# Head sums as accumulating float32 transposes, and three instead of five weight units decoded ahead of the first turn

### Which function is being tuned?

```python
q = rotary(x @ Wq.T + bq); k = rotary(x @ Wk.T + bk); v = x @ Wv.T + bv   # 16 query heads, 8 key heads, D = 32
qp = features(q); kp = features(k)            # sin and cos of normalised projections
kv = einsum('bhsf,bhsd->bsfd', kp, v)         # summed over the heads of one token
att = einsum('bhsf,bsfd->bhsd', qp, kv) @ Wo.T + bo
x = layernorm(x + att)
gate, up = x @ Wg.T, x @ Wu.T                 # Wg, Wu, Wd: 4-bit codes times block scales, MLP_DIM = 4096
x = layernorm(x + (gelu(gate) * up) @ Wd.T)
```

### Which lines change?

`sum_heads` marks its 128 matmuls as transposes (`is_transpose=True`), still accumulating over the 8 key heads. Three units instead of five are decoded ahead of turn 0, and turns 0 and 1 now have one unit each; from turn 2 on the plan of units is the same. In ScalarE's list `narrow` and `whi` of units 3 and 4 are gone; in VectorE's list `dq` and `wlo` of units 3 and 4 are gone, `dq 2` stands behind `keep_low 1` and no longer ahead of `wlo 1`, and `wlo 2` stands behind `add 3`.

```diff
--- before.py
+++ after.py
@@ -1023,7 +1023,7 @@
                         last = nc.tensor.matmul(
                             row_bank[rt].rearrange("p (k h j) -> p k h j", k=KT, h=KT)[:, :, h, :],
                             prod[half][:, quarter * KT + h, g, :, :].rearrange("p t d -> p (t d)"), ident,
-                            start=(g == 0), stop=(g == KV_HEADS - 1))
+                            start=(g == 0), stop=(g == KV_HEADS - 1), is_transpose=True)
                 last.then_inc(sum_ready, 1)
 
             def project_o(rt):
@@ -1110,8 +1110,8 @@
                  ("square", 4), ("square", 5), ("narrow", 1), ("root", 1)] + [("wo_split", k) for k in range(KT)] + [("sine", 4),
                  ("sine", 5), ("rescore", 4), ("turned", 0), ("sine", 6), ("rescore", 5), ("sine", 7),
                  ("turned", 1), ("narrow", 2), ("table", ACT.Sqrt), ("spread", 0), ("spread", 1), ("deviation", 0),
-                 ("x1", 0), ("x1", 1), ("whi", 1), ("turned", 2), ("keep_high", 0), ("keep_high", 1), ("narrow", 3), ("whi", 2),
-                 ("narrow", 4), ("turned", 3), ("whi", 3), ("whi", 4), ("spread", 2)])
+                 ("x1", 0), ("x1", 1), ("whi", 1), ("turned", 2), ("keep_high", 0), ("keep_high", 1), ("whi", 2),
+                 ("turned", 3), ("spread", 2)])
 SCALAR_EARLY = {}
 SCALAR_MIDDLE = {0: [("spread", 3), ("deviation", 1)]}
 SCALAR_BETWEEN = {0: [("x1", 2), ("x1", 3)], 1: [("keep_high", 2), ("keep_high", 3)], LAST - 2: [("spread", 4), ("spread", 5)]}
@@ -1124,8 +1124,8 @@
                  ("product", 6), ("product", 7), ("norm_inverse", 1),
                  ("norm", 2), ("dif", 4), ("dif", 5), ("dif", 6), ("dif", 7), ("scores", 4), ("scores", 5),
                  ("turned_low", 0), ("scores", 6), ("product", 10), ("scores", 7), ("turned_low", 1), ("product", 11), ("product", 14),
-                 ("product", 15), ("add", 0), ("add", 1), ("wlo", 0), ("ln", 0), ("dq", 1), ("dq", 2), ("wlo", 1), ("keep_low", 0),
-                 ("keep_low", 1), ("dq", 3), ("wlo", 2), ("dq", 4), ("add", 2), ("wlo", 3), ("add", 3), ("wlo", 4), ("ln", 1)])
+                 ("product", 15), ("add", 0), ("add", 1), ("wlo", 0), ("ln", 0), ("dq", 1), ("wlo", 1), ("keep_low", 0),
+                 ("keep_low", 1), ("dq", 2), ("add", 2), ("add", 3), ("wlo", 2), ("ln", 1)])
 VECTOR_EARLY = {2: [("keep_low", 2), ("keep_low", 3)], LAST - 2: [("add_ffn", 0)], LAST - 1: [("seed", 0)],
                 LAST: [("step", S_VAR), ("shift", 0), ("last_rows", 0)]}
 VECTOR_BETWEEN = {LAST - 1: [("step", S_VAR64)]}
@@ -1140,11 +1140,11 @@
 
 
 
-FIRST_UNITS = 5
+FIRST_UNITS = 3
 UNIT_PLAN = {}
 for _turn in range(LAST):
     _next = FIRST_UNITS + sum(len(v) for v in UNIT_PLAN.values())
-    _count = 2 if _turn >= NT + FIRST_HALVES and (_turn % 2 == 1 or _turn == 3 * CHUNKS) else 0 if _turn < 2 else 1
+    _count = 2 if _turn >= NT + FIRST_HALVES and (_turn % 2 == 1 or _turn == 3 * CHUNKS) else 1
     UNIT_PLAN[_turn] = tuple(range(_next, min(_next + _count, ALL_UNITS)))
 
 ROW_SHAPE = (BATCH, TT, HEADS // TT, QUARTERS, SEQ // HEADS // QUARTERS, HID)
```

### What did one profiled run look like?

The page is one execution under the profiler, slowest core; times in us unless marked ns, Lnnn a source line. Parts: engine busy times, 40 slices in busy tenths (PEclk is TensorE's granted clock), DMA queues, the critical chain, the costliest instruction groups (busy, mean ns, idle before and its releaser), DMA issues.

```text
span 347.8 us, 5258 instructions; the slowest of 8 cores (346.5 to 347.8 us)
## 1 busy us (share of the span) xinstructions
PE 335.3 (96%) x1886; PEld 190.0 (55%) x1886; DVE 309.6 (89%) x626; ACT 192.1 (55%) x306; POOL 33.9 (10%) x24
## 2 busy tenths in 40 slices
PE   5999999999999999999999999999999999989992
PEld 1349589698776444444444444444444444567760
DVE  0779999899789999999999999999989999997575
ACT  2556896674764465364455456354555455544355
POOL 0500796601000000000000000000000000000000
PEclk9899999999999999999999999999999999999997
DMA  7994010013114323332332332233234313310003
GB/s 181 312 271 144 1 33 2 0 62 121 32 32 122 121 73 115 115 123 66 117 121 64 119 122 85 99 121 91 92 122 109 133 62 121 122 32 2 0 2 121
DMA packets 17545, 32.86 MB, mean 94 GB/s; under 512 B 1904, under 2 KB 2288, under 8 KB 17392
## 3 DMA queue, kind: packets, MB, share of 16 engines
q1 hardware_dynamic: 16944, 31.48, 29.1%
q10 hardware_dynamic: 576, 1.05, 0.9%
HBM read 31.48 MB, written 1.05 MB: 94 GB/s over the span
## 4 chain that ended last, share of the span: by engine, by line
PE 90%; DVE 4%; DMA 2%; issue 2%; ACT 1%
PE bank L1055 46%; PE bank L1065 22%; PE bank L1023 8%; PE bank L944 4%; PE bank L1004 3%; PE bank L1040 3%; DMA zone_a<-wqkv 2%; PE bank L976 2%; PE bank L964 2%; PE bank L953 1%; DVE weights L855 1%; PE bank L1048 1%; DVE zone_c L902 1%; DVE zone_d L872 0%; DVE zone_c L893 0%
## 5 line engine op out<-in xcount | busy, mean ns | idle before, releaser
L1055 PE MATMUL bank<-x_transposed,zone_a 128*128 128x512 f16 (+1 forms) x384 | 65.0, 326 | 0.9 <-DVE zone_c L906 0.9
L1055 PE MATMUL bank<-x_transposed,weights 128*128 128x512 f16 (+1 forms) x360 | 64.6, 336 | 0.0
L855 DVE SCALAR_TENSOR_TENSOR weights<-fp_bits,scale_ring 128x1024 f32<-128x1024 fp8e5 x48 | 59.3, 1235 | 0.2
L1055 PEld LDWEIGHTS bank<-x_transposed,zone_a 128*128 128x128 f16 x384 | 37.5, 98 | 27.9 <-issue 1.8
L1055 PEld LDWEIGHTS bank<-x_transposed,weights 128*128 128x128 f16 x360 | 35.1, 98 | 28.2 <-issue 0.8
L513 ACT ACTIVATE zone_c<-bank 128x512 f32<-128x512 f32 (+1 forms) x39 | 20.0, 513 | 42.0 <-PE bank L1055 41.8
L1055 PE MATMUL bank<-x_transposed,zone_b 128*128 128x512 f16 x192 | 42.7, 379 | 0.0
L559 ACT ACTIVATE zone_d<-zone_c 128x512 f16<-128x512 f32 (+1 forms) x39 | 21.5, 551 | 36.9 <-DVE zone_c L906 36.9
L493 ACT ACTIVATE codes<-code_ring 128x512 uint8<-128x512 uint8 x48 | 29.8, 621 | 7.5 <-DMA code_ring<-codes 2.9
L1065 PE MATMUL bank<-zone_a,zone_d 128*128 128x512 f16 x144 | 33.5, 379 | 0.0
L1065 PE MATMUL bank<-weights,zone_d 128*128 128x512 f16 x144 | 33.5, 379 | 0.0
(11 more groups left out here) (115 smaller groups left out, 462.2 us busy)
## 6 DMA issues: line engine op xcount, KB each, us to landing
code_ring<-codes SPq DMA_DIRECT2D x48, 256.0 KB, 3.2
scale_ring<-scales SPq DMA_DIRECT2D x48, 256.0 KB, 2.9
zone_a<-wqkv ACTq DMA_DIRECT2D x4, 256.0 KB, 9.2
zone_a<-xblk SPq DMA_DIRECT2D x4, 256.0 KB, 8.8
zone_a<-wqkv SPq DMA_DIRECT2D x4, 256.0 KB, 12.0
rows<-x_rows SPq DMA_DIRECT2D x1, 1024.0 KB, 15.5
wo_rows<-wo SPq DMA_DIRECT2D x1, 1024.0 KB, 18.1
out<-rows SPq DMA_DIRECT2D x4, 256.0 KB, 2.0
```

Source lines behind the costliest of these rows:

```text
L855: nc.vector.scalar_tensor_tensor(by_nibble(two(W32, u, UW)), by_nibble(two(BITS, u, UW).bitcast(F8)), FP4_BITS * FFN_SCALE, two(SCL, u, UC ...
L1055: last = nc.tensor.matmul(ps[:, lo:hi], hidden_weight(c, m, kt, a, nt), xt[:, h, kt, lo:hi], start=(kt == 0 and a + h == 0), stop=(kt == K ...
```

### How long did it take before?

| | |
|---|---|
| time of the profiled execution | 349.85 us |
| its span on the slowest core | 347.8 us (346.5 to 347.8 over the cores) |
| all three runs | 349.04, 378.08, 375.14 us (median 375.14) |
| TensorE (PE) busy | 335.3 us, 96% |
| VectorE (DVE) busy | 309.6 us, 89% |
| ScalarE (ACT) busy | 192.1 us, 55% |
| GpSimd (POOL) busy | 33.9 us, 10% |
| share of L1023 in the chain that ended last | 8% |
| shares of L1055 and L1065 in it | 46% and 22% |

### Did it help?

Run time went up by 0.96%.

The changed kernel is 1.0% slower: the ratio of its time to that of the kernel before is 1.0096, with a 95% interval from 1.0064 to 1.0128, or 3.4 us of about 350. Where no core's mean granted clock was near 0.91, it took 353.84 and 354.43 us and the kernel before 349.04 and 350.32 us, while the medians over all executions (367.14 and 374.98 us) and the profiled execution after the change (367.18 us, with cores 6 and 7 near 0.91) include other executions and are not compared. The plain means of these four times lie 4.5 us (1.3%) apart, at the upper end of the interval, so the size of the loss is less certain than its sign.

What follows compares the result with a forecast made beforehand. The prediction took TensorE to bound the stretch from the head sums to the first turns; -2.7 + 6.8 - 1.5, less 0.4, gave 2.2 us on 349.85, about 352; it forecast 351.5 us, range 346 to 355.5.

Steps and rivals of the forecast that it cites:

- A sum halves, 14 us over four: TensorE's head sums: one record per instruction instead of two, so each falls from 7.14 to about 3.7 us.
- The first two sums give nothing: Second output projection waits for VectorE's low half until 65.97 us, so the third sum still starts near 68.8 us.
- ScalarE turns the fourth row tile late: Near 83.2 instead of 78.8 us, behind unit 2's high half; last projection ends near 86.4, 2.8 us earlier.
- Two units cost 6.8 us of VectorE: Units 3 and 4 decoded in turns 0 and 1, 3.4 us each; idle time takes about 1.5 us.
- the fifth gelu product comes 2.6 us later: On VectorE: -2.7 + 6.8 - 1.5 = +2.6 us; less 0.4 us of slack, TensorE enters turn 6 2.2 us later.
- Both engines are full to the end: After TensorE enters turn 6, TensorE and VectorE have no idle time, so the 2.2 us delay stays.
- 349.85 + 2.2, about 352 us: Whole kernel: the time before, 349.85 us, plus the 2.2 us by which TensorE enters turn 6 later.
- The other side: VectorE's later waits are TensorE's lateness; turns absorb both units, 2.8 to 7 us gain stays: 343 to 347 us.

Runs made afterwards that it cites:

- the filled kernel: The changed kernel with TensorE's four waits filled: first two sums computed twice, unused matmuls (6, 8 and 16) at the other waits; 351.41 and 352.31 us.

### Why was the prediction right and wrong?

The main cause of the measured 1.0% (3.4 us) is TensorE's clock on the cores that end last. The changed kernel makes TensorE wait at four places where it hardly waited before: 4.5 us behind the first two sums, 1.8 us ahead of the first x1 transposes, 2.1 us ahead of the last projection and 2.0 us ahead of turn 3. The first two waits come with the shorter sums alone. The last one comes with the new order of the units alone, and the third only where both parts stand together. Near such a wait the granted clock falls from 1.00 to 0.50, and where that meets work that the end hangs on (the last projection, turn 3), the core ends up to 2.4 us later. With the waits filled by matmuls that nobody uses, the clock stayed at 1.00 and every core ended 279.1 to 279.6 us after the first attention addition (VectorE adds the attention's output for the first row tile; it is the common event by which the cores are compared), against 279.2 to 281.6 us in the changed kernel and 278.2 to 278.5 us before. The remaining 0.9 us is the schedule's.

Point by point:

- *A sum halves, 14 us over four.* Right: 64 records in 7.14 us became 32 in 3.5 us.
- *The first two sums give nothing, since the second projection waits for VectorE.* Right: TensorE waits 4.5 us there, and the first attention addition did not move. Even a fall of the clock behind this wait cost nothing.
- *ScalarE turns the fourth row tile late, so the last projection ends only 2.8 us earlier.* Right for the schedule: turn 0 starts 17.0 instead of 19.8 us after the addition on the cores whose clock held there. The others had 18.4 to 18.7, as the last projection took about 4.45 instead of 2.75 us. (In its sum the prediction then uses 2.7 us for this gain.)
- *Two units cost 6.8 us of VectorE, of which idle time takes 1.5.* Mis-sized. The 3.4 us for a unit were read ahead of the turns. With the new plan alone, VectorE's fifth gelu product (the one that frees a bank for turn 6) came 3.9 us later, so 2.9 us of the 6.8 were taken. Leaving out the decoding of both units with the waits filled gave back only 0.47 us, as it had mostly run while ScalarE worked.
- *So the fifth gelu product comes 2.6 us later, and the end 2.2.* Too large: with the clock held, the product came 1.1 us later, and the end 0.9.
- *Both engines are full to the end, and TensorE's clock is in no term of the sum.* This is the step that failed. The prediction itself placed the late turning of the fourth row tile, and so a wait ahead of the last projection, and priced what follows the wait at full speed. There the clock fell on four of the six cores, for 1.6 to 1.8 us; with a fall in turn 3 as well it was 2.4 us, on the cores that decide the time. The wait of 2.0 us ahead of turn 3, which the two units bring, was not foreseen.
- *"349.85 + 2.2, about 352 us".* The sum gave 2.2 us of loss, and the forecast of 351.5 us is 0.5% over the profiled 349.85; measured were 1.0%, 353.84 and 354.43 us. That it came as near as that is partly luck: the schedule was priced 1.3 us too high (2.2 instead of 0.9), which hid part of the missing 2.4 us of the clock.
- *The other side: the turns absorb the two units and 2.8 us or more stay.* They absorbed 2.9 of the 6.8 us, not all.

The halves can be read apart. With the transposes alone the ratio was 1.0036: the one core whose clock held around turn 2 gained 0.7 us, the other seven lost 0.8 to 2.1 us. With the plan alone it was 1.0112. With the clock held, then, the plan costs about 1.6 us on top of the short sums (from 0.7 us gained to 0.9 us lost), as far as one core shows the first figure. Five units ahead of turn 0 look like the better plan with the short sums too: the intervals of 1.0036 and 1.0096 still touch, but the mean spans of the cores with a clock above 0.96 (348.0 against 349.7 us) point the same way.

### What carries over to other kernels?

Work taken off an engine that is then made to wait is not simply free time: on TensorE a wait of 2 us in front of a chain that matters cost up to 1.7 us more where the clock fell, so price each new wait by what follows it, and look for a place where it falls into slack instead. Filling the waits with unused matmuls served to show the cause; no run here shows it to be a remedy. Count what another engine must do in the stretch that starts earlier; with the sums left as they were, a unit moved from ahead of the turns into them cost 2 us each, although VectorE's total was the same. Where cores that share nothing end apart, compare them by a common event before comparing kernels.

### What was not expected of the hardware?

- The clock fell to 0.50 near idle times of 2.03 and 2.07 us on some cores and not on others: in the changed kernel, core 0 and core 5 both waited about 2 us ahead of the last projection, which took 2.76 us on one and 4.45 us on the other. Core 2 waited 2.03 us ahead of turn 3 without a fall. With the plan alone three of eight cores had a fall at that wait, and in the kernel with the decoding left out none of eight.
- A float32 transpose that accumulates shows as one record of about 110 ns, the float32 matmul with the identity as two. The Trainium skill ("TensorE: Matmul & The Clock Gate", section "Terms") lists a transpose mode that makes float32 4 times faster; the rows show a factor of 2 here (7.14 to 3.5 us).
- The same page of the Trainium skill, section "Part 4: PE-mode transpose", says that the full clock does not engage in transpose mode, as such work does not count as busy in the way matmuls do. In the filled kernel 64 float32 records of accumulating transposes became 128 in a row, 14.2 us long, and the clock stayed at 1.00 through them and behind them on all cores. In the changed kernel core 2 ran nothing but transposes from 67.59 to 79.45 us, and its clock, 0.50 from 75 to 78 us, was back at 1.00 from 79 us on. The measurement decides here.
